# Order of projection, patches and normalisation in the first turns of a fused attention kernel

**Trace summary.** The page is one execution under the profiler, slowest core; times in us unless marked ns, Lnnn a source line. Parts: engine busy times, 40 slices in busy tenths (PEclk is TensorE's granted clock), DMA queues, the critical chain, the costliest instruction groups (busy, mean ns, idle before and its releaser), DMA issues.

```text
span 1248.1 us, 24056 instructions
## 1 busy us (share of the span) xinstructions
PE 1132.1 (91%) x7728; PEld 1104.5 (88%) x7728; DVE 903.9 (72%) x1261; ACT 631.0 (51%) x2007; POOL 872.6 (70%) x851
## 2 busy tenths in 40 slices
PE   4778999999999999999999975199999999999995
PEld 3678999999999999999999965199999999999995
DVE  2699999999999999999999992344444444444441
ACT  1554666766667667666666652033333433433431
POOL 1176889999999999999999998344454454454452
PEclk9888999999999999999999997599999999999998
DMA  8873120230321203202210000767777777777770
GB/s 270 252 145 131 53 102 15 102 105 15 102 82 38 102 17 103 103 17 102 81 39 14 14 17 26 249 197 260 226 250 252 253 252 252 253 249 252 250 251 4
DMA packets 72209, 171.64 MB, mean 138 GB/s; under 512 B 23774, under 2 KB 45610, under 8 KB 67520
## 3 DMA queue, kind: packets, MB, share of 16 engines
q1 hardware_dynamic: 62240, 151.07, 37.3%
q0 software_dynamic: 9888, 19.54, 4.4%
HBM read 142.64 MB, written 31.68 MB: 140 GB/s over the span
## 4 chain that ended last, share of the span: by engine, by line
POOL 48%; PE 38%; DVE 5%; issue 4%; DMA 1%; ACT 1%; POOLq 0%; SPq 0%; DVEq 0%; ACTq 0%
POOL at_av_prod L801 31%; PE experts_p_oe L1097 17%; PE experts_p_he L1084 15%; POOL rows L815 8%; POOL at_rstd L774 2%; POOL at_weight L792 2%; PE experts_p_te L1073 2%; PE at_p_h L469 2%; DVE at_qk_prod L628 2%; POOL at_rstd_h L774 2%; DVE at_score L657 1%; PE at_p_yT L488 1%; PE at_p_qkv L516 1%; POOL at_veps L772 1%; POOL at_shift L785 1%
## 5 line engine op out<-in xcount | busy, mean ns | idle before, releaser
L801 POOL TENSOR_TENSOR at_av_prod<-at_weight,at_qv 128x1536 f32<-128x1536 f32 x196 | 441.4, 2273 | 3.9
L628 DVE TENSOR_TENSOR at_qk_prod<-at_qv,at_p_qkv 128x2304 f32<-128x2304 f32 x98 | 249.9, 2550 | 16.6 <-ACT at_qv L605 11.5
L657 DVE TENSOR_REDUCE at_score<-at_qk_prod 128x288 f32<-128x2304 f32 x98 | 249.7, 2548 | 1.3
L1058 ACT ACTIVATE experts_hT<-experts_p_he,w 128x384 f32<-128x384 f32 x216 | 125.7, 582 | 231.9 <-PE experts_p_he L1084 226.8
L992 POOL DMA_INDIRECT out<-experts_y_out,experts_token x108 | 109.7, 1016 | 185.7 <-DVE experts_y_out L1039 177.0
L488 PE MATMUL at_p_yT<-ident,at_av_prod 128*128 128x128 f32 x1764 | 212.4, 275 | 8.9 <-POOL at_av_prod L801 8.8
L469 PE MATMUL at_p_h<-WT,x_sb 128*128 128x196 f32 x1176 | 215.8, 334 | 4.3 <-PEq L132 2.9
L1097 PE MATMUL experts_p_oe<-w,experts_hT 128*128 128x192 f32 x1296 | 216.6, 326 | 0.0
L1097 PEld LDWEIGHTS experts_p_oe<-w,experts_hT 128*128 128x128 f32 x1296 | 209.8, 190 | 0.0
L488 PEld LDWEIGHTS at_p_yT<-ident,at_av_prod 128*128 128x128 f32 x1764 | 197.4, 143 | 10.7 <-POOL at_av_prod L801 10.6
L1084 PE MATMUL experts_p_he<-experts_xn_part,w_part 128*128 128x384 f32 x1080 | 201.3, 344 | 1.8 <-DVE experts_xn_part L1027 1.8
(11 more groups left out here) (143 smaller groups left out, 1505.7 us busy)
## 6 DMA issues: line engine op xcount, KB each, us to landing
w_part<-w_part SPq DMA_DIRECT2D x36, 1536.0 KB, 6.6
x_sb<-xT SPq DMA_DIRECT2D x84, 448.0 KB, 6.0
w<-w_rows SPq DMA_DIRECT2D x36, 675.0 KB, 4.0
experts_x_in<-rows SPq DMA_DIRECT2D x36, 288.0 KB, 3.3
experts_x_in<-rows SPq DMA_DIRECT2D x36, 103.5 KB, 3.1
w_part<-at_w_high SPq DMA_DIRECT2D x4, 768.0 KB, 4.4
w_part<-w SPq DMA_DIRECT2D x4, 768.0 KB, 6.4
w_rows<-w SPq DMA_DIRECT2D x4, 576.0 KB, 12.3
```

The costliest lines, as they stand in the source:

```text
L628: nc.vector.tensor_tensor(qk_prod[:], q.broadcast_to([128, HEADS, HEADS, DV]), k, ALU.mult).then_inc(qk_done, 1)
L657: nc.vector.reduce_sum(score[t.parity][:, t.two * HEADS:(t.two + 1) * HEADS] .rearrange("p h k s -> p (h k s)"), qk_prod[:].rearrange("p ( ...
L801: last = nc.gpsimd.tensor_tensor(piece.rearrange("p (k h d) -> p k h d", k=HEADS, h=h1 - h0), w[:, :, h0:h1].broadcast_to(shape), v.unsque ...
L1058: nc.scalar.activation(hT[:, m, :], p_h[(KH * u + m) % 4][:, 0:TILE], ACT.Gelu, bias=b1[u][:, m:m + 1]).then_inc(gelu_done, 1)
```

**Old kernel.**

- Time, median of 3 runs: 1248.78 us (1245.64 to 1249.58)
- The profiled execution, its own time and its span: 1250.11 us, span 1248.1 us
- Busy share of the span: TensorE 91%, weight loads 88%, VectorE 72%, GpSimd 70%, ScalarE 51%
- Busy between 200 and 720 us (520 us of the pipeline): TensorE 505.0, VectorE 507.6, GpSimd 493.4, ScalarE 346.0 us
- VectorE idle before the first product of queries and keys (L628): 11.54 us, released by ScalarE's copy of the projection (L605)
- Chain of waits from 26.6 to 46.8 us: patches of tiles 0, 1, 2; normalising tile 0; transposes; patches of tile 3; low copies; projection of tile 0; its copy
- Chain of waits, later: VectorE from 46.8 to 107 us, TensorE to 147 us, then GpSimd to the end of the pipeline
- ScalarE near 50 us: high copy L542, patch copy L553, mean L561, squares L576, low copies L557 and L558, normalising L596 and L598: 0.37, 0.32, 0.33+0.19, 0.46+0.19, 0.27+0.26, 0.48+0.48 us
- TensorE near 50 us: subtraction L477: 0.36 us
- Granted TensorE clock, 37 to 39, 39 to 43, 43 to 46.4, 46.4 to 52 us: 1.00, 0.63, 0.50, 0.96

**Reference program.**

```python
tokens = einsum('npd,hd->nph', patches, W) + b                 # 768 -> 192: "patches"
x = layernorm(tokens)                                          # "normalise"
q, k, v = split(x @ W_attn.T, 3)                               # 192 -> 576: "query, key and value"
o1, o2 = sdpa_over_heads(q1, k1, v), sdpa_over_heads(q2, k2, v)  # within a token, 12 x 12 heads
h = tokens + ((o1 - lam * o2) * (1 - LAMBDA_INIT)) @ W_out.T
h = h + the chosen expert's MLP of layernorm(h)
```

**Modification.** The instructions and semaphores stay the same; their order changes on two engines, in a few turns at the start. In turns 3 and 4 (`EARLY`) TensorE puts the subtraction and the projection of tiles 0 and 1 ahead of the patches of tiles 3 and 4, and ScalarE puts the low copies and the copy of the projection ahead of its passes over these patches. In turn 2 ScalarE normalises tile 0 first of all, and in turn 3 it normalises tile 1 between the low copies and the copy of the projection. From turn 5 on the order is that of before. The operations that are only moved into functions of their own (`transpose`, `subtract`, `project`, `high`, `low`, `normalise`, `copy_qv`) are the same in text and are left out here.

```diff
+    EARLY = (3, 4)
...
         @block.tensor
         def _(pe):
...
+            def step(i, u):
+                early = i * STEPS + u in EARLY
+                transpose(i, u)
+                if early:
+
+                    subtract(i, u)
+                    project(i, u)
+                t = At(i, u, PATCH_AT)
+                if t.there:
...
+                    mm = nc.tensor.matmul(p_h[:, 0:DG], c["one_row"][:], c["bias"][:], start=False, stop=True)
+                    mm.then_inc(patch_done, 1)
+                if not early:
+                    subtract(i, u)
+                t = At(i, u, SUM_AT)
...
+                if not early:
+                    project(i, u)
                 t = At(i, u, OUT_AT)
...
         @block.scalar
...
+            def step(i, u):
+                now = i * STEPS + u
+                early = now in EARLY
+                if now == XN_AT:
+                    normalise(i, u)
+                high(i, u)
+                if early:
+                    low(i, u)
+                    if now == XN_AT + 1:
+                        normalise(i, u)
+                    copy_qv(i, u)
                 t = At(i, u, PROB_AT)
...
                     nc.scalar.copy(h0_sb[t.u][:], p_h[:, 0:DG]).then_inc(h0_done, 1)
-                t = At(i, u, NORM_AT)
-                if t.there:
-                    act.wait_ge(less_xt_done, t.tile + 1)
-                    nc.scalar.copy(xT[:, 1, :], p_xT[:, 0, 0:128]).then_inc(low_copied, 1)
-                    nc.scalar.copy(xT[KB:128, 2, :], p_xT[KB:128, 0, 128:256]).then_inc(low_copied, 1)
+                if not early:
+                    low(i, u)
                 t = At(i, u, PATCH_AT)
...
                     nc.scalar.copy(yT[:], p_yT[:, :, 0:128]).then_inc(yt_copied, 1)
...
+                if now not in (XN_AT, XN_AT + 1):
+                    normalise(i, u)
+                if not early:
+                    copy_qv(i, u)
```

More of the change, by code:

```diff
@@ L452, in _, with transpose @@
         def _(pe):
-            def step(i, u):
+            def transpose(i, u):
                 t = At(i, u, NORM_AT)
@@ L462, in step, with subtract, project @@
                     mm.then_inc(xt_done, 1)
+            def subtract(i, u):
+                t = At(i, u, NORM_AT)
+                if t.there:
+                    pe.wait_ge(xt_copied, t.tile + 1)
+                    nc.tensor.matmul(p_xT[:, 0, :].rearrange("p (x n) -> p x n", x=2), c["neg_ident"][:], xT[:, 0:3:2, :],
+                                     start=False, stop=True, skip_group_check=True).then_inc(less_xt_done, 1)
+            def project(i, u):
+                t = At(i, u, QKV_AT)
+                if t.there:
+                    if t.tile == 0:
+                        pe.wait_ge(qkv_high, 1)
+                        pe.wait_ge(qkv_low, len(QKV_PIECES))
+                    pe.wait_ge(low_copied, 2 * (t.tile + 1))
+                    wait(pe, qkv_copied, t.tile)
+                    wait(pe, qk_done, t.tile)
+                    for n, (wp, k, xp) in enumerate(QKV_JOBS):
+                        for half in range(2):
+                            mm = nc.tensor.matmul(p_qkv[:, half, 0:QKV_HALF], xT[:, xp, :],
+                                                  w_qkv[wp][:, k, half * QKV_HALF:(half + 1) * QKV_HALF],
+                                                  start=n == 0, stop=n == len(QKV_JOBS) - 1)
+                    mm.then_inc(qkv_done, 1)
+            def step(i, u):
[4 more added lines that the diff above has]
+                    project(i, u)
                 t = At(i, u, PATCH_AT)
@@ L472, in step @@
                     mm.then_inc(patch_done, 1)
-                t = At(i, u, NORM_AT)
-                if t.there:
-                    pe.wait_ge(xt_copied, t.tile + 1)
-                    nc.tensor.matmul(p_xT[:, 0, :].rearrange("p (x n) -> p x n", x=2), c["neg_ident"][:], xT[:, 0:3:2, :],
-                                     start=False, stop=True, skip_group_check=True).then_inc(less_xt_done, 1)
+                if not early:
+                    subtract(i, u)
                 t = At(i, u, SUM_AT)
@@ L535, in _, with high @@
             nc.scalar.copy(w_qkv[0][:], w_qkv_upper).then_inc(qkv_high, 1)
-            def step(i, u):
+            def high(i, u):
                 t = At(i, u, NORM_AT)
@@ L542, in step, with low, normalise, copy_qv @@
                     nc.scalar.copy(xT[:, 0:3:2, :], p_xT[:, 0, :].rearrange("p (x n) -> p x n", x=2)).then_inc(xt_copied, 1)
+            def low(i, u):
+                t = At(i, u, NORM_AT)
+                if t.there:
+                    act.wait_ge(less_xt_done, t.tile + 1)
+                    nc.scalar.copy(xT[:, 1, :], p_xT[:, 0, 0:128]).then_inc(low_copied, 1)
+                    nc.scalar.copy(xT[KB:128, 2, :], p_xT[KB:128, 0, 128:256]).then_inc(low_copied, 1)
+            def normalise(i, u):
+                t = At(i, u, XN_AT)
+                if t.there:
+                    act.wait_ge(shift_done, t.pair + 1)
+                    wait(act, xt_done, t.tile - 1)
+                    nc.scalar.activation(xn[t.two][:, 0:128], h0_sb[t.u][:, 0:128], ACT.Identity, bias=shift[:, t.one],
+                                         scale=rstd[:, t.one])
+                    nc.scalar.activation(xn[t.two][:, 128:D + KB].rearrange("p (x f) -> p x f", x=2),
+                                         h0_sb[t.u][:, 128:D].unsqueeze(1).broadcast_to([128, 2, KB]), ACT.Identity,
+                                         bias=shift[:, t.one], scale=rstd[:, t.one]).then_inc(xn_done, 1)
+            def copy_qv(i, u):
+                t = At(i, u, QKV_AT)
+                if t.there:
+                    act.wait_ge(qkv_done, t.tile + 1)
+                    wait(act, av_done, t.tile - GT + 1)
+                    nc.scalar.copy(qv[t.slot][:], p_qkv[:, :, 0:D]).then_inc(qkv_copied, 1)
+            def step(i, u):
[9 more added lines that the diff above has]
+                    copy_qv(i, u)
                 t = At(i, u, PROB_AT)
```

**Forecast.** Nothing saturated; VectorE's product starts and later waits set the time. Earlier normalisation and first product were outweighed by later turns, putting the third product at 60.9 instead of 58.68 us: about 2.2 us lost, 1251.0 us, range 1246.5 to 1254.0.

**After the run.** New time over old: 1.0033, so close to no change.

The kernel after takes 1252.05 us (median of 19 runs, 1249.51 to 1254.21), the kernel before 1248.22 us (19 runs, 1245.64 to 1253.14). The ratio is 1.0033, 95% interval 1.0024 to 1.0041: slower by about 4 us. The profiled execution of after took 1253.18 us, its span is 1251.2 us (1248.1 before).

What follows compares the result with a forecast made beforehand.

Steps and rivals of the forecast that it cites:

- Normalising first gains 1.5 us: Turn 2, GpSimd's shift at 36.36 us: normalisation, moved ahead of the passes over patches, starts about 1.5 us before 37.91.
- The first product comes 3.3 us earlier: Turn 3: patches of tile 3 (3.21 us) leave the path; projection ends near 43 instead of 46.2 us.
- Turn 4 gives it back: Turns 3 and 4: second product only some 1.5 us earlier; patches of tile 4 start near 50.2 instead of 46.44 us.
- The third product starts near 60.9 us, 2.2 us late: VectorE: third copy ends near 60.6 instead of 57.17 us; with 1.5 us of slack, product near 60.9 instead of 58.68.
- The low clock: Turn 3: tile 0's projection was taken at 2.74 us, still at the low clock.
- The start of the sum: Profile of the kernel before, with its third product at 58.68 us, from which the forecast reckoned its delay.
- The way to the other side: Clock stays high, patches of tile 4 get through in time, 3.3 us are kept: 1245.5 us; chance of faster 0.10.
- The whole kernel moves by what the third product moves: After the third product VectorE is busy without gaps, so the whole kernel moves by about 2.2 us.
- The strongest rival: From the follow-ups: time lost in patches of turns 0 and 1, 2.5 us longer in the change's profile; no chance given.
- A second rival: From the follow-ups with added matmuls: clock alone costs, order nothing; 1248 to 1249 us with ten; no chance given.

**Why the prediction was right in its sign and short in its size.**

The forecast was a small loss: 2.2 us, 1251.0 us. Measured are 1252.05 us and a ratio of 1.0033 (1.0024 to 1.0041), a loss of about 4 us, within the range of 1246.5 to 1254.0 us. The interval lies on both sides of the 0.3% that parted the forecast's likeliest case (no difference beyond 0.3%, chance 0.71) from a slower kernel (0.19).

In what follows a turn runs from TensorE's transposes of one tile of 128 tokens to those of the next; turn 3 projects tile 0 to query, key and value, turn 4 tile 1. "Product" is VectorE's product of queries and keys, one for each tile. The change was profiled in two executions.

**The main cause** is the order of turn 4. With normalising tile 0 first as the only change the kernel took 1246.77 us (before: 1249.44 beside it). With the projection ahead of the patches in turn 3 besides, it took 1248.65 us; with it ahead in turn 4 instead, 1252.15 us, 5.4 us more than with normalising alone and about as much as the whole change (1252.05 and 1252.91; in ratios to before 1.0023 against 1.0033 and 1.0035). So a gain of 2.6 us is hidden in the change, and the projections put ahead lose some 6.

The traces show two ways in which turn 4 loses. First, the steps of one tile no longer run beside the patches of another: TensorE's transposes, ScalarE's copy of the rounded part (high copy), TensorE's subtraction, ScalarE's copies of the remainder (low copies), and TensorE's projection. In the change TensorE stood idle in turn 4 for 1.41 us until the high copy, which is behind ScalarE's passes over patches, for 0.64 us until the low copies and for 2.15 us until the normalisation of tile 2; with normalising alone it waited there for 0.72 and 0.27 us. At a granted clock of 1.00 the turn takes 8.63 us instead of 5.24. Of these 3.4 us, 2.6 are left at the third product (58.13 against 55.56 us) and 1.2 at the last of the 98. Second, turn 4 or turn 5 holds a stretch at the low clock in four of the five profiles with the projection ahead in turn 4 (granted clocks from 0.57 to 0.73), and in none of the other three (0.96 to 1.00 from 46.4 to 60 us). How the measured 4 us divide between the two is not shown.

Times from the traces, in us (the last column is the median of all runs of the program, which were taken in several sets):

| Program | Start of transposes of tile 0 | Turn 3 | Turn 4 | Turn 5 | Start of third product | This execution | Median of its runs |
|---|---|---|---|---|---|---|---|
| Before | 38.83 | 7.18 | 5.60 | 5.25 | 58.68 | 1250.11 | 1248.22, 1249.44, 1249.05 |
| Tile 0 normalised first, alone | 37.71 | 5.59 | 5.24 | 5.24 | 55.56 | 1248.60 | 1246.77 |
| Projection ahead in turn 3 only | 37.83 | 7.63 | 5.96 | 5.24 | 58.40 | 1248.36 | 1248.65 |
| Projection ahead in turn 4 only | 39.66 | 5.59 | 10.44 | 6.91 | 62.95 | 1252.93 | 1252.15 |
| The change | 39.79 | 7.60 | 8.64 | 6.92 | 63.29 | 1253.18 | 1252.05 |
| The change, another execution | 37.93 | 7.66 | 10.18 | 5.24 | 61.35 | 1251.65 | 1252.91 |
| The change with ten added matmuls | 37.92 | 7.66 | 11.23 | 5.18 | 62.34 | 1252.73 | 1252.75 |
| The change with five added matmuls | 37.92 | 6.00 | 8.63 | 5.24 | 58.13 | 1248.73 | 1251.20 |

- *Normalising first gains 1.5 us.* Right, and too small: alone it moved the third product by 3.1 us and the kernel by 2.6. The pause of TensorE ahead of turn 3 shrank with it (from 2.14 to 0.66 us), and the patches and projection behind it ran at 2.26 and 1.55 us instead of 3.21 and 2.74. That the shorter pause is the reason was not tried by itself.
- *The first product comes 3.3 us earlier.* About right: 42.82 us instead of 46.76 in the second execution of the change, 45.48 in the first, which had lost 2.46 us ahead of turn 2.
- *Turn 4 gives it back.* Right. At full speed it takes 8.63 us with the projection ahead and 5.24 without: 3.4 us. That VectorE would wait for the second product (1.74 us in the first profile, 3.77 in the second) and then for the third (4.20 and 2.90) came as said.
- *The third product starts near 60.9 us, 2.2 us late.* Close in a run with an undisturbed start: 61.35 us in the second execution; 63.29 less 2.46, that is 60.83, in the first, there by two errors that cancel. In the first execution the patches of tile 4 came earlier than the 50.2 us reckoned (51.65 less 2.46), and from there to the third projection it took 9.44 us instead of 8.2. In the second they came at 50.97 us and the stretch behind took 8.18 us as forecast, but the projection of tile 1 ahead had taken 2.77 us, not the 1.7 us reckoned.
- *The low clock* is the term that was too small: the forecast had it in turn 3 only and took the path behind at full speed. The idle times that the new order makes were followed by further stretches at the low clock: in one execution patches of tile 5 at 3.70 us (2.16 before), in another the projection of tile 1 at 2.77 us (1.58 before). In the profiles these made a turn 1.5 to 1.7 us longer each. At full speed all through, the change with five added matmuls had its third product at 58.13 us, ahead of the 60.9 us, so the forecast's figure needs slow stretches to come out. With five matmuls filled into the pause behind the patches of tile 4 the median was 1251.2 us against 1252.91 for the change beside it, which fits, though the intervals of the ratios (1.0004 to 1.0028, 1.0021 to 1.0049) overlap. Where a slow stretch falls differs between executions of one program, so two profiles can't give its mean cost.
- *The start of the sum* was a profile of before that had the low clock in turn 3 too (granted 0.63 and 0.50 between 39 and 46.4 us) and took 1250.11 us, 1.9 us above the median of its runs. The forecast put the difference to this execution on top of a median. How often the other executions of before have that stretch is not on record, so this may be part of what the 2.2 us lack to the measured 4; that the figure came as near as it did is in part luck.
- *The way to the other side*, that the clock stays high and 3.3 us are kept (1245.5 us), did not come: in the one profile of the change's order without any slow stretch from turn 2 on (the one with five added matmuls) the third product still started at 58.13 us, 0.55 us ahead of before and 2.6 us behind normalising alone, and the kernel took 1248.73 us. Its first product, at 42.56 us, had been 4.2 us ahead.
- *The whole kernel moves by what the third product moves.* Not quite: 4.6 us at the third product of the first profile were 3.5 at the eighth (108.03, 104.50), 1.1 us coming back in a shorter mask of weights on VectorE, 3.6 at the last product and 3.1 at the end of the span. In the second profile 2.7 us became 1.8 at the eighth and 1.6 at the end. About 1 us came back in this way in every profile with a projection put ahead.

The strongest rival, that the loss is the slow start seen in the first profile (patches of tile 1 in 4.12 us), fails twice. With the projections in their old places the changed program gained. And a second execution of the change, with patches of tile 1 in 2.26 us, still took 1251.65 us, 2.6 us above the median of before beside it. The slow start is there in two of the eight profiles (the other is the one with the projection ahead in turn 4 only, 3.96 us); what it adds to a median is not known. A second rival, that only the clock costs and the order nothing, fails on the profile with a granted clock of 1.00 from 37 to 66 us, where turn 4 took 8.63 us instead of 5.24.

**What to carry to other kernels.**

In the fill of a pipeline, the first result's arrival is worth only what the following results can keep up with: VectorE's first input came up to 4 us earlier and it spent that waiting for its second and third. Before putting a chain of short steps between two engines ahead of a long independent block, ask whether that block is what hides the chain's latency; here patches of about 2.2 us hid the copies, and moving them behind made one turn 3.4 us longer, even with the clock at its full level. Moving only what has its inputs early and delays nobody (normalising tile 0 ahead of the passes) was the part of the change that paid. And where executions of one program differ by several us, as here, a difference between two profiles is not yet a difference between two medians.

**What the runs showed of the hardware.**

- The same instructions on the same data ran at different speeds in different executions: the patches of tile 1 took 4.12 us in one profile of the changed program and 2.26 us in another. The granted clock of 31 to 37 us reads 1.00 in both, so the duration of the matmuls has to be looked at beside the clock. The Trainium skill, in "TensorE: Matmul & The Clock Gate", section "What's actually happening", says that the number of slow matmuls at the start of one kernel, and their duration, vary from run to run. These two profiles agree with that as to the durations; with a clock that reads 1.00 they do not show that it is the same thing. Slow stretches with a lower granted clock came later in the fill too: 3.60 us for patches of tile 3 in one profile (0.82 and 0.71 between 39 and 46.4 us), 3.70 us for patches of tile 5 in the other (0.57 between 56 and 60 us).
- A pause of TensorE of 2.15 us, with 46.4 to 56 us at a granted clock of 1.00 ahead of it, was followed in the first profile by a clock of 0.57 over the next 4 us, where the patches took 3.70 us, and in the second profile, after 2.14 us, by 1.00 and 2.16 us. The pause alone does not tell which it will be.
